# A gate layer on TensorE: the second projection also as seven half-size products, with the leading product copied between PSUM banks

**Profiler page.** The page is one execution under the profiler, slowest core; times in us unless marked ns, Lnnn a source line. Parts: engine busy times, 40 slices in busy tenths (PEclk is TensorE's granted clock), DMA queues, the critical chain, the costliest instruction groups (busy, mean ns, idle before and its releaser), DMA issues.

```text
span 2410.9 us, 30768 instructions; the slowest of 8 cores (2407.6 to 2410.9 us)
## 1 busy us (share of the span) xinstructions
PE 2393.2 (99%) x11070; PEld 1082.4 (45%) x11070; DVE 1325.5 (55%) x2157; ACT 502.2 (21%) x741; POOL 187.7 (8%) x359
## 2 busy tenths in 40 slices
PE   9999999999999999999999999999999999999998
PEld 3444444444444444444444444444444444444443
DVE  8987666444454845454427666544444844545416
ACT  5333333111111111111101333111111111111100
POOL 0000000000000000000200000000000000000100
PEclk9999999999999999999999999999999999999999
DMA  6674544555555555555693454555555555555591
GB/s 213 190 205 121 88 79 80 90 88 87 87 88 87 88 87 88 88 88 88 113 207 99 80 86 79 90 87 87 87 87 87 86 89 87 88 87 87 99 195 70
DMA packets 86596, 247.57 MB, mean 103 GB/s; under 512 B 24096, under 2 KB 24096, under 8 KB 86448
## 3 DMA queue, kind: packets, MB, share of 16 engines
q0 software_dynamic: 51008, 185.69, 45.7%
q1 hardware_dynamic: 35440, 59.91, 8.1%
HBM read 404.95 MB, written 20.97 MB: 177 GB/s over the span
## 4 chain that ended last, share of the span: by engine, by line
PE 93%; DVE 3%; DVEq 1%; DMA 1%; issue 1%; ACT 0%; SPq 0%; ACTq 0%; POOLq 0%
PE pp L504 62%; PE pp L432 9%; PE pp L425 8%; PE pp L527 7%; PE pp L304 3%; PE pp L305 3%; PE pp L306 3%; DVEq L913 1%; DMA stg<-x 1%; DVE Rf L914 0%; DVE bsw L916 0%; DMA wq<-h 0%; DVE tb L912 0%; DVE R L796 0%; DVE R L797 0%
## 5 line engine op out<-in xcount | busy, mean ns | idle before, releaser
L504 PE MATMUL pp<-R,ws 128*128 128x512 bf16 x5120 | 1146.8, 379 | 0.3 <-DVE ws L785 0.3
L504 PEld LDWEIGHTS pp<-R,ws 128*128 128x128 bf16 x5120 | 500.9, 98 | 604.6 <-issue 0.8
L782 DVE TENSOR_TENSOR ws<-wq 128x512 bf16<-128x512 bf16 x256 | 108.5, 424 | 704.0 <-DMA wq<-h 376.9
L504 PE MATMUL pp<-R,wq 128*128 128x512 bf16 x2048 | 483.8, 379 | 0.0
L504 PEld LDWEIGHTS pp<-R,wq 128*128 128x128 bf16 x2048 | 200.4, 98 | 241.6
L1101 ACT ACTIVATE tb<-pp 128x512 f32<-128x512 f32 x64 | 38.3, 598 | 1044.9 <-PE pp L504 1044.9
L1229 POOL DMA_DIRECT2D wq<-h x256 | 135.1, 528 | 1410.7 <-PE pp L504 1356.4
L432 PE MATMUL pp<-R,wq 128*128 128x512 bf16 x1024 | 241.9, 379 | 0.0
L1051 ACT ACTIVATE R<-tb,scl_sb 128x512 bf16<-128x512 f32 x256 | 177.4, 718 | 228.9 <-DVE tb L813 191.3
L527 PE MATMUL pp<-R 128*128 128x512 bf16 x1024 | 221.3, 379 | 0.0
L784 DVE TENSOR_TENSOR ws<-wq 128x1024 bf16<-128x1024 bf16 x256 | 175.2, 684 | 0.0
(11 more groups left out here) (121 smaller groups left out, 1409.2 us busy)
## 6 DMA issues: line engine op xcount, KB each, us to landing
wq<-h POOLq DMA_DIRECT2D x256, 512.0 KB, 5.7
wq<-w POOLq DMA_DIRECT2D x64, 512.0 KB, 6.0
stg<-x SPq DMA_DIRECT2D x22, 1024.0 KB, 8.1
R<-w POOLq DMA_DIRECT2D x32, 512.0 KB, 20.6
Rf<-x1f SPq DMA_DIRECT2D x16, 512.0 KB, 24.4
out<-Rf SPq DMA_DIRECT2D x32, 256.0 KB, 2.3
x1b<-x1b SPq DMA_DIRECT2D x16, 256.0 KB, 7.9
x1f<-x1f SPq DMA_DIRECT2D x8, 512.0 KB, 8.8
```

The source lines that it names most:

```text
L504: mm = t.matmul(bank(7 * rr + j), w[:, b * 128:(b + 1) * 128], R[:, a, 4 * q + b, :], start=q == 0 and b == 0, stop=q == 3 and b == 3)
L782: v.tensor_add(e[:, 0:512], quad(0, 1), quad(3, 4))
```

**Timings so far.**

| what | value |
| --- | --- |
| device time, median of 3 (lowest to highest) | 2415.11 us (2414.05 to 2816.5) |
| the profiled execution: time, span of its slowest core | 2412.46 us, 2410.9 us |
| TensorE busy, granted clock | 2393.2 us (99%), 0.999 to 1.0 of full speed on all cores |
| VectorE, ScalarE, GpSimd busy | 1325.5 us (55%), 502.2 us (21%), 187.7 us (8%) |
| chain that ended last | TensorE 93%, VectorE 3% |
| a stretch of the gate, 215 to 415 us: TensorE, VectorE, ScalarE busy | 198.55, 127.62, 75.30 us of 200 us |
| matmuls of the gate, both passes | 1024 (w2, line 432) and 880 recorded of 896 (w1, line 425) |

**Task.**

```python
def layer(x):                                   # x: (4, 4096, 1024) fp32
    x = layernorm(x + causal_conv(x, filt))     # 2048 taps along the sequence
    h = silu(x @ w1.T * w1_s) * (x @ w2.T * w2_s)   # w1, w2: (4096, 1024), the gate
    h = gelu(h @ h1.T * h1_s)                       # h1, h2: (4096, 4096)
    h = gelu(h @ h2.T * h2_s)
    return layernorm(x + h @ w3.T * w3_s)           # w3: (1024, 4096)
```

**Patch.** Each block now takes four weight quarters of 1024 columns, w1 and w2 side by side, so that one VectorE instruction sums both. The seven products are made twice, for w1 (w = 0) and w2 (w = 1): fourteen groups of four matmuls, 56 a block. Each product set uses three banks (X, W, Y), six in all. ScalarE copies the leading product from bank X to bank Y, where TensorE adds another product to it, in place of the VectorE addition in SBUF. There are four weight slots for the gate, the sums of w1 and w2 lie in other places (part of them written over the loaded weights), and the sums of the gate's outputs are made per block for blocks 0 to 11 and in one go for blocks 12 to 15 at the start of the hidden layer. In the first block the bf16 conversions of the last two convolution tiles come behind the block's own ScalarE work.

```diff
+GSLOT = 4
...
-GP1, GP2, GP5, GP6, GV0, GP7, GV1, GP4, GV2, GP3, GV3 = range(1, 12)
-NGG = 11
+
+GP1, GP5, GP6, GP2, GP7, GP4, GP3 = ((2 * i + 1, 2 * i + 2) for i in range(7))
+NGG = 14
...
+    slots = [wq[i][:] for i in range(NSLOT)] + [R[:, S4, 12:16, :].rearrange("p b c -> p (b c)")]
+    gs = [[gsa[:, i, :] for i in range(3)],
+          [gsb[:, 0, :], gsb[:, 1, :], R[:, S7, 12:14, :].rearrange("p b c -> p (b c)")]]
+    e0, e1 = ([Rf[:, a, 3, i * 512:(i + 1) * 512] for a in S6] for i in range(2))
+
+    def slot_of(k):
+
+        j = k % KPASS
+        return j % GSLOT if j < NOG else (j - NOG) % NSLOT
+
+    def loaded(k):
+
+        return 16 * len([u for u in range(k + 1) if slot_of(u) == slot_of(k)])
...
-                ka = p * KPASS + 2 * r
-                a, b = wq[ka % NSLOT], wq[(ka + 1) % NSLOT]
-                S = [gate_s(p, r, i) for i in range(4)]
-                X, Y, W, V0, V1, V2, V3 = (bank(7 * r + i) for i in range(7))
+                k = p * KPASS + 2 * r
+                wa, wb = slots[slot_of(k)], slots[slot_of(k + 1)]
+                sa, sd, sc = gs[r % 2]
+                X, Y, W = ([bank(6 * r + i + w) for w in range(2)] for i in (0, 4, 2))
 
                 def x1T(ic, rows):
                     return R[:, XT[p], 2 * ic + rows, :]
 
-                def room(i, sem, count):
-
-                    if r > (i == 0):
-                        t.wait_ge(sem, count)
-                    elif p == 0:
-
-                        t.wait_ge(s_take, 13 + (i + 7 * r) // 2)
+                def tsum(i):
+                    return lambda ic: R[:, TS, 4 * i + ic, :]
+
+                def bank_free(i):
+
+                    if p == 0:
+                        t.wait_ge(s_take, 13 + i // 2)
                     else:
-
-                        t.wait_ge(s_y, p * 16 - 8 + i + 7 * r + 1)
-
-                def half(bk, w, rhs, first=True):
+                        t.wait_ge(s_y, p * 16 - 8 + i + 1)
+
+                def half(bk, a, w, rhs, first=True):
                     for ic in range(4):
-                        mm = t.matmul(bk, w[:, ic * 128:(ic + 1) * 128], rhs(ic), start=first and ic == 0,
+                        o = w * 512 + ic * 128
+                        mm = t.matmul(bk[w], a[:, o:o + 128], rhs(ic), start=first and ic == 0,
                                       stop=ic == 3, skip_group_check=not first)
                     mm.then_inc(s_gp, 1)
 
-                def direct(bk, half, rows):
-                    for ic in range(NIC):
-                        o = half * 1024 + ic * 128
-                        mm = t.matmul(bk, b[:, o:o + 128], x1T(ic, rows), start=ic == 0, stop=ic == NIC - 1)
-                    mm.then_inc(s_gp, 1)
-
-                tsum = lambda i: lambda ic: R[:, TS, 4 * i + ic, :]
-                t.wait_ge(s_wq[ka % NSLOT], 16 * (ka // NSLOT + 1))
-                room(0, s_g, 4 * n - 4)
-                half(X, a[:, 0:512], lambda ic: x1T(ic, 0))
-                room(1, s_silu, 4 * n - 1)
-                half(Y, a[:, 512:1024], lambda ic: x1T(4 + ic, 0))
-                room(2, s_gc, 3 * n - 2)
+                b11, b21, b22 = lambda ic: x1T(ic, 0), lambda ic: x1T(4 + ic, 0), lambda ic: x1T(4 + ic, 1)
+                t.wait_ge(s_wq[slot_of(k)], loaded(k))
+                if r < 2:
+                    bank_free(6 * r)
+                else:
+                    t.wait_ge(s_silu, 4 * (n - 2) + 1)
+                half(X, wa[:, 0:1024], 0, b11)
+                if r < 2:
+                    bank_free(6 * r + 1)
+                else:
+                    t.wait_ge(s_g, 4 * (n - 2) + 1)
+                half(X, wa[:, 0:1024], 1, b11)
                 t.wait_ge(s_gw, n + 1)
                 t.wait_ge(s_tsum, 2 * (p + 1))
-                half(W, S[0], tsum(0))
-                t.wait_ge(s_gt, 3 * n + 1)
-                half(X, S[1], tsum(1), False)
-                t.wait_ge(s_wq[(ka + 1) % NSLOT], 16 * ((ka + 1) // NSLOT + 1))
-                room(3, s_gc, 3 * n)
-                direct(V0, 0, 0)
-                t.wait_ge(s_gt, 3 * n + 2)
-                half(X, S[2], tsum(2), False)
-                room(4, s_g, 4 * n - 3)
-                direct(V1, 0, 1)
-                t.wait_ge(s_gt, 3 * n + 3)
-                half(X, a[:, 1536:2048], tsum(3), False)
-                room(5, s_g, 4 * n - 1)
-                direct(V2, 1, 0)
-                t.wait_ge(s_gc, 3 * n + 2)
-                half(W, S[3], lambda ic: x1T(4 + ic, 1), False)
-                room(6, s_g, 4 * n - 2)
-                direct(V3, 1, 1)
+                if r == 0:
+                    bank_free(2)
+                else:
+                    t.wait_ge(s_silu, 4 * (n - 1) + 3)
+                half(W, sa, 0, tsum(0))
+                if r == 0:
+                    bank_free(3)
+                else:
+                    t.wait_ge(s_g, 4 * (n - 1) + 3)
+                half(W, sa, 1, tsum(0))
+                for w in range(2):
+                    t.wait_ge(s_gt, 6 * n + 1 + w)
+                    half(X, sd, w, tsum(1), False)
+                t.wait_ge(s_wq[slot_of(k + 1)], loaded(k + 1))
+                for w in range(2):
+                    half(Y, wb[:, 0:1024], w, b21, False)
+                for w in range(2):
+                    t.wait_ge(s_gt, 6 * n + 3 + w)
+                    half(X, wa[:, 1024:2048], w, tsum(2), False)
+                for w in range(2):
+                    t.wait_ge(s_gt, 6 * n + 5 + w)
+                    half(X, wb[:, 1024:2048], w, tsum(3), False)
+                for w in range(2):
+                    t.wait_ge(s_gc, 4 * n + 1 + w)
+                    half(W, sc, w, b22, False)
...
         def gate_wsum(p, r):
 
             n, k = p * NB + r, p * KPASS + 2 * r
-            h = wq[k % NSLOT]
-            A11, A12, A21, A22 = (h[:, i * 512:(i + 1) * 512] for i in range(4))
-            S = [gate_s(p, r, i) for i in range(4)]
-            v.wait_ge(s_wq[k % NSLOT], 16 * (k // NSLOT + 1))
-            if p > 0 and r == 0:
+            wa, wb = slots[slot_of(k)], slots[slot_of(k + 1)]
+            a11, a21, a12, a22 = wa[:, 0:1024], wa[:, 1024:2048], wb[:, 0:1024], wb[:, 1024:2048]
+            sa, sd, sc = gs[r % 2]
+            if r >= 2:
+                v.wait_ge(s_gp, NGG * (n - 2) + GP3[1])
+            elif p == 0:
+                v.wait_ge(s_ab, 14 + 2 * r)
+            else:
                 v.wait_ge(s_pw3, p * 16 - 8)
-            elif r >= 2:
-                v.wait_ge(s_gp, NGG * (n - 2) + GP3)
-            v.tensor_add(S[0], A21, A22)
-            v.tensor_sub(S[2], A11, A21)
-            v.drain()
-            v.tensor_sub(S[1], S[0], A11)
-            v.drain()
-            v.tensor_sub(S[3], A12, S[1]).then_inc(s_gw, 1)
+                if r == 1:
+                    v.wait_ge(s_out[0], 32 * p)
+            v.wait_ge(s_wq[slot_of(k)], loaded(k))
+            v.wait_ge(s_wq[slot_of(k + 1)], loaded(k + 1))
+            v.drain()
+            v.tensor_add(sa, a21, a22)
+            v.drain()
+            v.tensor_sub(a21, a11, a21)
+            v.tensor_sub(sd, sa, a11)
+            v.drain()
+            v.tensor_sub(sc, a12, sd).then_inc(s_gw, 1)
...
-        def gate(n, i, bk, og, arr, b, c, group):
+        def gate(n, i, h, og, arr, b, c):
 
             v.wait_ge(s_silu, 4 * n + i)
-            v.wait_ge(s_gp, NGG * n + group)
-            v.scalar_tensor_tensor(R[:, arr, b, :], bk, scl[:, NOG + og:NOG + og + 1], c,
+            v.scalar_tensor_tensor(R[:, arr, b, :], h, scl[:, NOG + og:NOG + og + 1], c,
                                    ALU.mult, ALU.mult).then_inc(s_g, 1)
 
+        def add_w(n, r, c, copy, w, group):
+
+            v.wait_ge(s_gt, 6 * n + copy + w)
+            v.wait_ge(s_gp, NGG * n + group[w])
+            v.tensor_add(c, c, bank(6 * r + 2 + w)).then_inc(s_gc, 1)
+
         def gate_end(p, r):
 
             n = p * NB + r
-            V1, V3 = bank(7 * r + 4), bank(7 * r + 6)
-            gate(n, 4, V1, r, G12, r, c3, GV1)
-            gate(n, 2, V3, NB + r, G22, r, ta, GV3)
+            add_w(n, r, c4, 3, 0, GP3)
+            add_w(n, r, e0[p], 3, 1, GP3)
+            v.drain()
+            gate(n, 4, e0[p], r, G12, r, c4)
...
                 if r > 0:
                     gate_end(p, r - 1)
-                v.wait_ge(s_gt, 3 * n + 1)
-                v.wait_ge(s_gp, NGG * n + GP2)
-                v.tensor_add(c4, c4, Y).then_inc(s_gc, 1)
-                if r > 0:
-                    gate_sums(p, r - 1)
                 elif p == 0:
-
                     stats(NT - 1)
-                    normal(NT - 1)
-                gate(n, 1, V0, r, G11, r, c4, GV0)
-                v.wait_ge(s_gt, 3 * n + 3)
-                v.wait_ge(s_gp, NGG * n + GP5)
-                v.tensor_add(ta, ta, W).then_inc(s_gc, 1)
                 if r + 1 < NB:
                     gate_wsum(p, r + 1)
                 else:
                     wsum(p * 2 * HST)
-                gate(n, 3, V2, NB + r, G21, r, tbb, GV2)
```

(144 more changed lines are left out.)

**Predicted.** TensorE was taken to set the gate's pace: 27.6 us saved at most, less 8 for copy waits, 8 for VectorE waits and 3 for conversions, gives 8 us gained. Forecast 2407 us, range 2388 to 2421.

**Effect.** Change in run time: +0.51%.

The changed kernel takes 2428.84 us (median of 7), the kernel before beside it 2414.71 us; the ratio is 1.0051, with a 95% interval of 1.0039 to 1.0063. The 128 matmuls are gone, and the kernel is slower by half a per cent.

What follows compares the result with a forecast made beforehand.

Steps and rivals of the forecast that it cites:

- 60 matmuls become 56: Gate, TensorE: 12.95 us for 60 matmuls becomes 12.1 us a block, at most 27.6 us gained over 32 blocks.
- one chain of VectorE: Gate block: tile landing, weight sums, output sums, gate product and addition end 12.8 us behind a release recurring every 12.1 to 12.4.
- the work behind the tile: VectorE in a gate block: weight sums 2.8 us, output sums 1.9, a gate product 0.75, an addition 0.7.
- about 6.6 us after that release: Gate block: VectorE's weight sums start this long after both tiles' slots come free, late in the block, 1.7 us apart.
- Some 0.7 us in every second block, 8 us: Gate: TensorE's wait for VectorE before its final products, in every second of the 24 blocks with output sums.
- the strongest way to a slower end: Gate: second tile a microsecond later or VectorE's chain longer, pacing every block at over 13 us; time near 2428 us.
- The copies between banks: Gate: TensorE waits for the copy between second and last product pair, about 0.25 us a block with weight load, 8 us.
- The moved conversions: They hold up the stores that the gate's first output sum awaits, costing about 3 us once.

**Why the prediction was wrong.**

Forecast were 8 us gained (2407 us, 2388 to 2421); measured were 14 us lost (2428.84 against 2414.71 us, ratio 1.0051). The main cause: at the end of a block TensorE waits for VectorE's additions (19 waits over the 32 blocks, 30.4 us in all, on the slowest core), because VectorE first waits for the block's second weight tile. On that core VectorE sat idle ahead of its weight sums until a tile landed 23 times, 71.4 us in all; in the kernel before, never. Two tiles are now needed at once, their slots come free together late in the block, and in the two blocks read the second landed 7.1 and 8.5 us after its slot was free. With the same tiles asked for one block earlier (six slots instead of four in the second pass) that pass went from 206.2 to 214.1 us to 197.0 to 200.6 us; nothing else was changed. For the first pass the cause is shown less directly: with the reloads of the weights left out, tiles and traffic at once, it took 196.2 us instead of 214.5 to 224.6, and the whole kernel 2388.22 us.

- That 60 matmuls become 56 and that this is worth at most 27.6 us was right: with the reloads left out 25.6 us were gained.
- That the wait for the tiles, the weight sums and the output sums forms one chain of VectorE was right in kind, and so was the work behind the tile: 6.15 us forecast, 6.1 us measured from the first weight sum (310.18) to TensorE's last products (316.26). The step that failed is a size: the sums were to start "about 6.6 us after that release" of the slot. Measured in two blocks in a row are 8.5 us (slot free at 301.72, sums at 310.18) and 7.1 us. The 6.6 us came from tiles issued 4.3 us apart in the kernel before; the pair now comes as one burst, and its second tile lands 8.2 us after its issue there (6.7 to 8.2 us, median 7.1, for the tiles of the fourth slot in the second pass). "Some 0.7 us in every second block, 8 us" became 30.4 us of waits for the additions on the slowest core, 5.8 us of them in the second block of the first pass.
- This was also named as the strongest way to a slower end, "the second tile lands a microsecond later", with 2428 us. The mechanism is the one that came about; that its time is met within a microsecond is luck in part, since it counts nothing for the clock and has every block paced, where 19 waits came in 32 blocks.
- The granted clock was missing in the sum. After some of the waits TensorE ran at the lower level: a wait of 2.77 us on the slowest core was followed by eight matmuls in 3.44 us instead of 1.89. On that core the first pass had a mean clock of 0.95 over 216 us and the second 0.99 over 215 us, 1.00 in the kernel before. In the trace that is 23.9 us of the gate at the lower level; summed over the starts of the matmuls in it, beyond 0.216 us each, 10.6 us were lost. The cores with the lowest clock (0.994 and 0.995) are the slowest two, but the clock is not all that makes the cores unequal: with matmuls put into the waits it came back to 0.998 or more, and the spans still ran from 2412.7 to 2423.3 us. The time stayed at 2425.13 us there, so the clock's share is worked out and not shown by a run of its own.
- The copies between banks were put at 8 us. With the reloads left out the first pass takes 196.2 us for 193.5 us of matmuls, so that everything of this kind is worth about 2.7 us a pass; it was sized somewhat too high.
- The moved conversions were put at 3 us once. The wait is there, 5.8 us in the second block, but putting the conversions back alone left it at 5.0 us and the time at 2423.04 us, which the intervals do not tell from 2428.84. With the reloads left out the wait was gone. So it goes with the tiles and the stores being in flight together; which holds up which stays open.

The terms for core 1, the slowest, by the starts of its matmuls in both passes of the gate, changed kernel against the kernel before: 27.6 us of matmuls saved; gaps of more than 0.6 us (the waits) 36.4 against 4.2 us, 32.2 more; 10.6 us lost at the lower clock against none; small gaps 4.5 against 0.4 us, 4.1 more. That is 19.3 us more, and the core's span grew by 19.6 us (2428.3 against 2408.7 us). This says where the time went, not what each term would give back: with the clock nearly restored the kernel was hardly faster, because the chain of VectorE still set the pace.

That the output sums lie on the chain was tested too: behind the last gate product instead of ahead of the first, they left 6.7 us of waits for the additions and most executions at 2407.7 to 2411.7 us, but 9.9 us came back as waits for the copies which those additions release.

**What to carry to other kernels.**

A buffer that one engine frees and another needs a block ahead has its own clock: add up release, landing and all the work behind it on the waiting engine, and hold the sum against the block's new, shorter period. When two loads are needed together, take the landing of the second behind the first, from a stretch where such a pair is in flight, and not the landing of one alone. An engine that is busy for some 70% of the time (VectorE here, 147 of 216 us) can still be late for most blocks because of where in its order it waits.

**What the runs showed of the hardware that was not expected.**

Waits of TensorE well below a block's length can already cost clock, but the length of the wait alone doesn't tell: on the slowest core 2.77 us were followed by eight matmuls in 3.44 us, 2.04 us by eight in 2.67 us, and 5.80 us by a stretch of 7 us at a mean clock of 0.58, while after 2.17 us on another core, and after 2.77 us on a core of the run with six slots, eight matmuls took the usual 1.89 us. A store of 512 KB took 11.1 us to land beside weight tiles and 3.9 us without them.
